# Token stage: query diagonals signalled unit by unit, one small spread of the last block's gate weights, and W2's bias multiplied from the gate rows

### Which function is being tuned?

```python
# attention over t = tokens of one image, xn = normed t, feature by feature
scores = einsum('bti,btj->btij', Q, K) / 8            # Q, K, V = xn @ W + b
t = t + einsum('btij,btj->bti', softmax(scores), V)
logits = xf @ gate_w + gate_b                    # xf: normed tokens, (N, 64)
probs = softmax(logits)
top2_vals, top2_idx = top_k(probs, 2)
cw = zeros((N, 8)).at[arange(N)[:, None], top2_idx].add(top2_vals)
out = 0
for e in range(8):
    h = gelu(xf @ W1[e] + b1[e], approximate=False)   # (N, 128)
    out += cw[:, e:e+1] * (h @ W2[e] + b2[e])         # (N, 64)
t = t + out
```

### What was edited?

Four things are done. `qd` is signalled once per unit, by GpSimd and by VectorE for the first group, and TensorE waits for the unit that it takes. The last block's gate weights go to a buffer of their own, `last_gates`, by one transfer that reads the 128 used values of each expert only (128 partitions x 8 pieces of 512 bytes, 512 KB), in place of four transfers of 512 KB. The transfer and the buffer `gt_f` are gone: W2's bias, laid out on the host by place (`by_place`, 32 rows by 256 columns), is multiplied with `g_rows` straight into `out_ps`, ahead of the transposes, which now accumulate on it. For that `g_rows` has two buffers, and the copy into it waits for the transposes two blocks back.

```diff
--- before.py
+++ after.py
@@ -1017,7 +1017,7 @@
         w_1 = sb("w_1", [TP, E, EH])
         w_1b = sb("w_1b", [EH, E])
         w_2 = sb("w_2", [EH, E, C])
-        w_2b = sb("w_2b", [E, C])
+        w_2b = sb("w_2b", [4 * E, NT * C])
         two_ident = sb("two_ident", [TP, C])
         half_power = tokens_in.half_power
         unread = sb("unread", [TP, 1])
@@ -1062,9 +1062,9 @@
         g_sum = sb("g_sum", [TP, 2, NT])
         g_p = sb("g_p", [TP, NT, E])
         g_w = sb("g_w", [TP, E, 2, 2])
-        g_rows = sb("g_rows", [4 * E, TP])
-        gt_f = sb("gt_f", [E, 2, BT])
+        g_rows = sb("g_rows", [4 * E, 2, TP])
         gates = sb("gates", [EH, E // 2, 2, 2, 2 * TP])
+        last_gates = sb("last_gates", [EH, E, TP])
         he = sb("he", [EH, E, 2, 2 * TP])
         mo = sb("mo", [TP, BT])
         o_sb = sb("o_sb", [TP, 2, NT, C])
@@ -1119,8 +1119,7 @@
         s_vt = sem("vt_filled")
         s_vs = sem("vst_ready")
         s_pr = sem("prep_step")
-        s_qd = sem("qd_ready")
-        s_qf = sem("first_unit_qd_ready")
+        s_qd = sem("unit_qd_ready")
         s_sc = sem("scores_filled")
         s_ex = sem("exp_done")
         s_r = sem("sums_filled")
@@ -1140,8 +1139,8 @@
         s_he = sem("hidden_gelu")
         s_moe = sem("moe_filled")
         s_gst = sem("gates_stored")
-        s_gf = [sem(f"gate_rows_loaded{i}") for i in range(2)]
         s_gld = [sem(f"gates_spread{i}") for i in range(E // 2)]
+        s_lg = sem("last_gates_spread")
         s_hg = sem("hidden_gated")
         s_wt = sem("gate_weights_transposed")
         s_wc = sem("gate_weights_copied")
@@ -1199,20 +1198,22 @@
             for c in range(NTB + 1):
                 if c < NTB:
                     sp.wait_ge(s_wc, c + 1)
-                    sp.dma_start(g_dram[c].rearrange("(r t) -> r t", t=TP), g_rows[:]).then_inc(s_gst, 16)
+                    sp.dma_start(g_dram[c].rearrange("(r t) -> r t", t=TP), g_rows[:, c % 2]).then_inc(s_gst, 16)
                     sp.wait_ge(s_gst, 16 * (c + 1))
-                    spread_gates(c, 0)
-                    wait(sp, s_moe, E * (c - 1))
-                    sp.dma_start(gt_f[:, c % 2], g_dram[c].rearrange("(e t) -> e t", t=BT)).then_inc(s_gf[c % 2], 16)
-                    spread_gates(c, 1)
-                    spread_gates(c, 2)
+                if c == NTB - 1:
+                    src = g_dram[c:c + 1].rearrange("o (e s t) -> o e s t", e=E, t=TP)[:, :, 0, :]
+                    sp.dma_start(last_gates[:], src.to_broadcast([EH, E, TP])).then_inc(s_lg, 16)
+                elif c < NTB:
+                    for i in range(3):
+                        spread_gates(c, i)
                 if c >= 2:
                     store_out(c - 2)
-                if c < NTB:
+                if c < NTB - 1:
                     spread_gates(c, 3)
             store_out(NTB - 1)
             for i in range(E // 2):
-                sp.wait_ge(s_gld[i], 16 * NTB)
+                sp.wait_ge(s_gld[i], 16 * (NTB - 1))
+            sp.wait_ge(s_lg, 16)
             for k in range(2):
                 sp.wait_ge(s_st[k], 16 * ((NTB + 1 - k) // 2))
 
@@ -1303,9 +1304,7 @@
                 if n == 0:
                     pe.wait_ge(s_tsf, NTB)
                     pe.wait_ge(s_thf, NTB)
-                    pe.wait_ge(s_qf, 1)
-                elif k == 0 or n == 1:
-                    pe.wait_ge(s_qd, q + 1)
+                pe.wait_ge(s_qd, n + 1)
                 for r in range(4):
                     if n == 0 and r == 2:
                         pe.wait_ge(s_g1, 2 * NTB)
@@ -1385,11 +1384,9 @@
                     wait(pe, s_mo, c)
                     if c == 0:
                         pe.wait_ge(s_at, 3 * NG)
-                    pe.wait_ge(s_gf[c % 2], 16 * (c // 2 + 1))
-                    mm(moe_ps[0:C, 0:n], w_2b[:], gt_f[:, c % 2, 0:n], True, False)
                 cols = slice(e % 2 * C, e % 2 * C + C)
                 src = he[:, e, 0:halves(c), 0:pairs(c) * TP]
-                i = mm(moe_ps[cols, 0:n], w_2[:, e, :], src, e == 1, e >= E - 2)
+                i = mm(moe_ps[cols, 0:n], w_2[:, e, :], src, e < 2, e >= E - 2)
                 i.then_inc(s_moe, 1)
 
             def gate_transposes(c):
@@ -1397,12 +1394,14 @@
                 mm(misc[0:4 * E, 0:TP], g_w[:].rearrange("p e h j -> p (e h j)"), ident[:]).then_inc(s_wt, 1)
 
             def out_transposes(c):
-                pe.wait_ge(s_mo, c + 1)
                 wait(pe, s_o, c)
                 if c == 0:
                     pe.wait_ge(s_y, NU)
+                pe.wait_ge(s_wc, c + 1)
+                mm(out_ps[:, 0:columns(c) * C], g_rows[:, c % 2], w_2b[:, 0:columns(c) * C], True, False)
+                pe.wait_ge(s_mo, c + 1)
                 for l in range(columns(c)):
-                    i = mm(out_ps[:, l * C:(l + 1) * C], mo[:, place(l):place(l) + TP], two_ident[:])
+                    i = mm(out_ps[:, l * C:(l + 1) * C], mo[:, place(l):place(l) + TP], two_ident[:], False, l == columns(c) - 1)
                 i.then_inc(s_ot, 1)
 
 
@@ -1531,8 +1530,9 @@
 
             def gate_copies(c):
                 act.wait_ge(s_wt, c + 1)
-                wait(act, s_gst, 16 * c)
-                A(g_rows[:], misc[0:4 * E, 0:TP], ACT.Copy).then_inc(s_wc, 1)
+                wait(act, s_gst, 16 * (c - 1))
+                wait(act, s_ot, c - 1)
+                A(g_rows[:, c % 2], misc[0:4 * E, 0:TP], ACT.Copy).then_inc(s_wc, 1)
 
             def moe_copy(c):
                 n = halves(c) * pairs(c) * TP
@@ -1672,18 +1672,15 @@
                 V.tensor_tensor(m_a[:, 0:n], own, over_c(k_cut[:, 0, 0:n]), ALU.mult).then_inc(s_pr, 1)
                 V.tensor_tensor(m_b[:, 0:n], own, over_c(k_cut[:, 1, 0:n]), ALU.mult).then_inc(s_pr, 1)
                 dve.wait_ge(s_pr, s + 5)
-                wait(dve, s_qd, q)
+                wait(dve, s_qd, GU * q)
                 V.tensor_tensor(zq[:, 0:n], m_a[:, 0:n], m_b[:, 0:n], ALU.min).then_inc(s_pr, 1)
 
             def first_diagonals():
 
                 dve.wait_ge(s_pr, PRS)
                 for k in range(GU):
-                    i = V.tensor_tensor(qd[:, 0, k], zq[:, k].unsqueeze(1).to_broadcast([TP, 8, C]),
-                                        slot[:, 0].unsqueeze(2).to_broadcast([TP, 8, C]), ALU.mult)
-                    if k == 0:
-                        i.then_inc(s_qf, 1)
-                i.then_inc(s_qd, 1)
+                    V.tensor_tensor(qd[:, 0, k], zq[:, k].unsqueeze(1).to_broadcast([TP, 8, C]),
+                                    slot[:, 0].unsqueeze(2).to_broadcast([TP, 8, C]), ALU.mult).then_inc(s_qd, 1)
 
             def collect(n):
 
@@ -1769,9 +1766,13 @@
                 c, e = divmod(k, E)
                 n = pairs(c) * TP
                 dve.wait_ge(s_he, k + 1)
-                dve.wait_ge(s_gld[e // 2], 16 * (c + 1))
                 v = he[:, e, 0:halves(c), 0:n]
-                V.tensor_tensor(v, v, gates[:, e // 2, e % 2, 0:halves(c), 0:n], ALU.mult).then_inc(s_hg, 1)
+                if c == NTB - 1:
+                    dve.wait_ge(s_lg, 16)
+                    V.tensor_tensor(v, v, last_gates[:, e:e + 1], ALU.mult).then_inc(s_hg, 1)
+                else:
+                    dve.wait_ge(s_gld[e // 2], 16 * (c + 1))
+                    V.tensor_tensor(v, v, gates[:, e // 2, e % 2, 0:halves(c), 0:n], ALU.mult).then_inc(s_hg, 1)
 
 
 
@@ -1867,9 +1868,8 @@
                 pool.wait_ge(s_pr, PRS * (q + 1))
                 wait(pool, s_sc, 2 * GU * (q - 1))
                 for k in range(units(q)):
-                    i = nc.gpsimd.tensor_tensor(qd[:, q % 2, k], zq[:, k].unsqueeze(1).to_broadcast([TP, 8, C]),
-                                                slot[:, 0].unsqueeze(2).to_broadcast([TP, 8, C]), ALU.mult)
-                i.then_inc(s_qd, 1)
+                    nc.gpsimd.tensor_tensor(qd[:, q % 2, k], zq[:, k].unsqueeze(1).to_broadcast([TP, 8, C]),
+                                            slot[:, 0].unsqueeze(2).to_broadcast([TP, 8, C]), ALU.mult).then_inc(s_qd, 1)
 
             pool.wait_ge(s_const, CONSTS)
             pool.wait_ge(s_init, EARLY_MEMSETS)
@@ -1902,6 +1902,14 @@
         tokens_in = TokenInputs(nc, ctx, sem)
         conv_stage(nc, d, samp_dram, px_dram, sem, tokens_in)
         token_stage(nc, d, samp_dram, g_dram, out, sem, tokens_in)
+
+
+def by_place(b2):
+
+    rows = np.zeros((E, 2, 2, NT, C), np.float32)
+    for l in range(NT):
+        rows[:, l % 2, l // 2, l] = b2
+    return rows.reshape(4 * E, NT * C)
 
 
 def laid_out(inp):
@@ -1939,7 +1947,7 @@
         "w_1": np.concatenate([f["W1"].transpose(1, 0, 2).reshape(C, E * EH)] * 2),
         "w_1b": f["b1"].T,
         "w_2": f["W2"].transpose(1, 0, 2).reshape(EH, E * C),
-        "w_2b": f["b2"],
+        "w_2b": by_place(f["b2"]),
     }
 
 
```

### Where does the old version spend its time?

The page is one execution under the profiler, slowest core; times in us unless marked ns, Lnnn a source line. Parts: engine busy times, 40 slices in busy tenths (PEclk is TensorE's granted clock), DMA queues, the critical chain, the costliest instruction groups (busy, mean ns, idle before and its releaser), DMA issues. The chain is left out here.

```text
span 1280.3 us, 26009 instructions; the slowest of 8 cores (1269.1 to 1280.3 us)
## 1 busy us (share of the span) xinstructions
PE 1169.4 (91%) x9169; PEld 975.7 (76%) x9169; DVE 1135.3 (89%) x4090; ACT 1034.7 (81%) x1090; POOL 722.1 (56%) x867
## 2 busy tenths in 40 slices
PE   5899899898999899899999999999988899988898
PEld 3788889888989899899998898999977533333444
DVE  7699999999999999999999999999978477888774
ACT  3899898898988898898998899999943477776565
POOL 2899988987889785455555555555544132331000
PEclk9999999999999999999999999999988599998798
DMA  1999899686898788787887579889930000000455
GB/s 39 217 236 247 237 249 251 212 235 210 235 242 242 211 236 234 225 236 214 246 230 226 188 212 250 217 241 236 233 80 3 1 1 1 1 1 2 134 195 165
DMA packets 67995, 226.31 MB, mean 177 GB/s; under 512 B 24193, under 2 KB 26331, under 8 KB 67859
## 3 DMA queue, kind: packets, MB, share of 16 engines
q1 hardware_dynamic: 67864, 224.64, 64.1%
HBM read 221.09 MB, written 3.53 MB: 175 GB/s over the span
## 5 line engine op out<-in xcount | busy, mean ns | idle before, releaser
L517 PE MATMUL t_ps<-tab,hx 112*124 112x116 f32 (+1 forms) x7200 | 826.9, 275 | 57.9 <-DVE acc L861 54.5
L517 PEld LDWEIGHTS t_ps<-tab,hx 112*124 112x124 f32 (+1 forms) x7200 | 806.7, 190 | 86.6 <-DVE acc L861 70.9
L861 DVE CUSTOM_DVE_ANT_0 t_ps<-t_ps,hy 124x261 f32<-124x261 f32 (+1 forms) x1600 | 635.5, 461 | 36.2 <-PE t_ps L517 34.7
L628 ACT ACTIVATE ab<-ab,hat_bias 112x1488 f32<-112x1488 f32 (+1 forms) x336 | 453.7, 1402 | 6.4 <-DMA ab<-px_dram 6.2
L904 POOL TENSOR_TENSOR dy<-iota_y,py 128x522 f32<-128x522 f32 x224 | 221.5, 989 | 256.5 <-DVE hx L813 256.0
L861 DVE DVE_READ_ACCUMULATOR2_ANT acc<- 124x1 f32 (+1 forms) x1600 | 222.6, 139 | 0.0
L813 DVE TENSOR_SCALAR hx<-ab 112x1488 f32<-112x1488 f32 (+1 forms) x224 | 210.2, 938 | 7.2 <-POOL hy L928 5.7
L928 POOL TENSOR_TENSOR hy<-dy,mask 128x522 f32<-128x522 f32 x224 | 213.1, 973 | 2.5 <-DVE hx L813 2.0
L618 ACT ACTIVATE dy<-dy 128x1044 f32<-128x1044 f32 (+1 forms) x112 | 109.3, 976 | 48.6 <-POOL dy L904 48.5
L636 ACT ACTIVATE hx<-ab 112x1488 f32<-112x1488 f32 (+1 forms) x112 | 146.5, 1308 | 0.0
L1467 ACT ACTIVATE e<-s_ps 128x1024 f32<-128x1024 f32 x98 | 95.0, 1021 | 39.8 <-PE s_ps L1222 39.8
(11 more groups left out here) (163 smaller groups left out, 854.4 us busy)
## 6 DMA issues: line engine op xcount, KB each, us to landing
ab<-px_dram SPq DMA_DIRECT2D x192, 651.0 KB, 7.5
ab<-px_dram SPq DMA_DIRECT2D x144, 504.0 KB, 8.0
gates<-g_dram SPq DMA_DIRECT2D x28, 512.0 KB, 6.7
px_dram<-px_raw SPq DMA_DIRECT2D x4, 279.0 KB
x_in<-in_x_dram SPq DMA_DIRECT2D x6, 128.0 KB, 9.2
s_in<-samp_dram SPq DMA_DIRECT2D x6, 128.0 KB, 10.0
out_dram<-o_sb SPq DMA_DIRECT2D x6, 128.0 KB, 6.3
px_dram<-px_raw SPq DMA_DIRECT2D x3, 216.0 KB
```

Of the source, the lines that this page charges most:

```text
L517: i = nc.tensor.matmul(t_ps[0:m, n % 2, p, 0:YC], hx[:, g % 2, first:first + m], tab[:, g * YC:(g + 1) * YC], start=True, stop=True)
L628: nc.scalar.activation(v, v, ACT.Abs, bias=hat_bias[:, 0:1]).then_inc(s_ab, 1)
L861: i = V.tensor_tensor_reduce(out=tv, in0=tv, in1=hy[0:m, g % 2, l], scale=1.0, scalar=0.0, op0=ALU.mult, op1=ALU.add, accum_out=acc[0:m, g ...
```

### What were the times without the change?

| | us |
|---|---|
| median of three runs | 1283.75 |
| lowest, highest | 1282.81, 1283.87 |
| span of the profiled execution, slowest core | 1280.3 |
| spans of the eight cores | 1269.1 to 1280.3 |
| TensorE matmul busy | 1169.4 (91%) |
| VectorE busy | 1135.3 (89%) |
| ScalarE busy | 1034.7 (81%) |
| GpSimd busy | 722.1 (56%) |

### What happened to the run time?

New time over old: 0.9951, so close to no change.

| | before | changed | ratio, 95% interval |
|---|---|---|---|
| first measurement, median us | 1283.28 | 1276.92 | 0.9951 (0.9937 to 0.9965) |
| again, beside two of the experiments, on one chip | 1281.74 | 1277.02 | 0.9962 (0.9947 to 0.9977) |

The changed kernel is faster by 6.4 us in the first measurement and by 4.7 us in the second. The forecast counted from 1283.75 us, a median of three runs; with a fourth the kernel before has the 1283.28 us of the table. A difference given with "plus or minus" is one of two means, with its 95% interval, and can differ by up to 0.7 us from that of the two medians.

A forecast was written before the change was run, and what follows sets the result against it. In the expert blocks TensorE, VectorE and the gate spreading were held nearly level, at the very end the last spread alone bound; 2.5 + 1.2 + 3.3 = 7.0 us gave 1276.7 us, range 1272.5 to 1281.2.

The forecast's parts named there:

- attention 2.5: Attention units: releasing query diagonals unit by unit removes TensorE's 4.1 us of waits; 2.5 us counted, VectorE being close behind.
- expert blocks 1.2: Six full expert blocks: moving the bias product saves 0.5 us net each, 3.2 us; 1.2 us counted, VectorE awaiting spread gates.
- end 3.3 us: Last block: one 512 KB transfer lands in 4.05 us, at 1268.7; hidden multiplications and Gelus then bind near 1272; 3.3 us gained.
- the direction: Whole kernel: faster by over 0.2%, chance 0.88; within 0.09, slower 0.03.
- strongest way to fail: End: last spread's 1,024 pieces of 512 bytes take 14 us, VectorE eats the other gains; about 1287 us, no own chance.

### Why was the prediction right in its sum, and wrong in its parts?

It forecast 1276.7 us and the time was 1276.92 us, 6.4 us less than before. Timed again on another chip, the change gave 4.7 us, ratio 0.9962 (0.9947 to 0.9977). Of its three terms (attention 2.5, expert blocks 1.2, end 3.3 us) the first was wrong altogether, the second rather too small and the third too large. Measured one by one they give 0, 2.0 and 2.0 us, so the errors did not cancel: 4.0 us are explained and 7.0 were forecast. That the forecast came within 0.2 us of the first measurement is luck; the direction, and two of the three mechanisms, are not.

**The main cause.** The gain is TensorE's time taken out of the head of the expert blocks, and the smaller transfer ahead of the end, in about equal parts as far as the intervals tell. With the bias product put back at the head of the block, a kernel was 2.0 us (plus or minus 1.7) slower than one that differed in nothing else, and 2.3 us (plus or minus 0.9) by its cores' spans. With the last block's four transfers put back it was 2.0 us (plus or minus 0.9) slower. Together, measured on two chips, they make 4.0 of the 4.7 us of the second measurement, and the rest is within the intervals. That rest is also all that is left for the second buffer of `g_rows`, which no run isolates.

**Attention (predicted 2.5 us, found none).** The step: TensorE waits 4.1 us for GpSimd's diagonals, so a signal for each unit gives most of it back. The waits did go, from nine of 4.1 us to one of 1.0 us on the slowest core, but the stage from the first to the last product of scores took 165.9 us before and 165.8 us after, averaged over the cores. With the signal by group alone put back, the waits were back at 4.0 us and the stage took 166.4 us, just as the kernels with a signal by unit on that chip (166.4 to 166.6 us). An effect of half a microsecond would be lost among cores that lie 2 us apart; 2.5 us would not. The page shows what took the wait's place. These are the matmuls of the scores, before and changed (busy, mean ns | idle before them, and what ended most of it):

```profile
L1222 PE MATMUL s_ps<-qd,kst 32*128 32x512 f32 x392 | 78.3, 688 | 5.8 <-POOL qd L1870 4.1
```

```profile
L1223 PE MATMUL s_ps<-qd,kst 32*128 32x512 f32 x392 | 78.8, 682 | 4.5 <-ACT e L1466 4.3
```

The matmuls had waited 4.1 us for the diagonals and 0.2 us for ScalarE's exponentials; now they wait 4.3 us for the exponentials, and their idle time is 4.5 us instead of 5.8. The wait for the diagonals was a short piece of a loop over scores, exponentials, sums and VectorE's reductions: in the chain of waits of 100 us of attention before the change, scores have 29.8%, sums 22.3%, the reduction on VectorE 9.4% and the exponentials 7.2%, and no diagonal stands among the larger parts. What ended the wait last in nine places was the diagonal, and right behind it stood the exponential. A wait's total tells what a wait ended on, not how far behind the next reason stands.

**Expert blocks (predicted 1.2 us, found 2.0 to 2.3).** The step took the bias product at its price at full clock, 1.07 us (one float32 product, which the trace shows as two records), counted 0.5 us net a block, and kept 1.2 us in all, since the loop through the gates doesn't shrink. By the times alone, 2.0 us plus or minus 1.7, that isn't refuted; by the cores' spans, 2.3 plus or minus 0.9, the term was too small. What it had wrong is the place: the gain isn't spread over six blocks. In the two kernels that differ only in the place of the bias the blocks between the first and the last took 55.1 and 55.3 us. In the first block the bias product costs more than 1.07 us: it takes 1.96 us there, since TensorE's granted clock stands at the lower of its two levels (1.2 of 2.4 GHz) behind the end of attention. The kernel before, TensorE on its slowest core:

```profile
1192.38 2.08 PE L1222 MATMUL fc_c<-nt_c,w 64*128 64x256 f32 x8
1194.38 1.96 PE L1222 MATMUL moe_ps<-gt_f,w_2b 8*64 8x512 f32 x2
1196.28 1.98 PE L1222 MATMUL moe_ps<-he,w 128*64 128x512 f32 x4
1198.18 0.64 PE L1222 MATMUL misc<-ident,g_w 128*32 128x128 f32 x2
```

and the changed kernel:

```profile
1190.29 2.08 PE L1223 MATMUL fc_c<-nt_c,w 64*128 64x256 f32 x8
1192.30 2.48 PE L1223 MATMUL moe_ps<-he,w 128*64 128x512 f32 x4
1196.00 0.41 PE L1223 MATMUL misc<-ident,g_w 128*32 128x128 f32 x2 [1.22 <-DVE g_w L1761]
```

The product is gone, TensorE gets to a pause of 1.22 us, and the transpose behind it takes 0.41 us, as at the upper level, where it had taken 0.64 us. The first block, from the last scores to the first copy of a sum, fell from 27.1 to 25.8 us, and with the product put back it took 26.9 us, against 25.9 in the kernel that differed in that alone. The tail may have given another 0.8 us, 12.5 us against 11.7, but single cores scatter by about 1 us there.

In a block at full clock there was little to win, as the prediction said. One block of the kernel before, in the chain of waits of its slowest core, is TensorE without a gap (some of its pieces; 11.85 us from copy to copy):

```profile
1235.50 1.03 PE out_ps L1222 x8
1236.53 2.01 PE moe_ps L1222 x6
1238.54 0.34 PE misc L1222 x2
1238.88 1.06 PE fc_c L1222 x8
...
1245.28 1.06 PE moe_ps L1222 x4
```

The same core of the changed kernel has the store and the spread of the gates in the chain in its place, 11.75 us from copy to copy:

```profile
1232.38 0.69 ACT he L1466
1233.07 0.14 ACT g_rows L1466
...
1233.22 1.40 DMA g_dram<-g_rows
...
1234.64 4.26 DMA gates<-g_dram
```

The product over 256 columns that took the other's place lasts 0.69 us, more than the half of 1.07 that the prediction took. So 0.4 us (1.07 less 0.69) left TensorE and 0.1 us left the block: the loop through the gates stood right behind. The other way that loop is no stop. With an extra product of 1.07 us in each block the same block took 12.48 us on seven of eight cores, 0.73 us longer, and the kernel lost 4.5 us (plus or minus 1.8), about all that the change had gained.

**The load of the rows was not the cause.** A rival reading was that the load of the eight rows stood in the way of the spreads. With the load kept and its result unread, the kernel took 1277.35 us, and VectorE waited 9.1 us a core for the large spreads. A kernel on that chip without the load, which had the diagonals signalled by group, took 1278.85 us and waited as long. With the load kept in both, the product at the head still cost its 2.0 us, and TensorE never waited for the rows: not once on any of the eight cores with the product put back.

**The end (predicted 3.3 us, found 2.0).** The mechanism is as predicted: one transfer issued right behind the store, and not a fourth one 3 us later. The term mis-sized is the transfer's landing. The prediction took the 4.05 us of a spread of the same 512 KB in pieces of 4 KB, but this one comes in pieces of 512 bytes, and it took 5.3 to 6.3 us. With the eight rows stored side by side, so that the same bytes come in 128 pieces of 4 KB, it landed after 3.6 to 3.9 us (5.1 to 5.8 in the changed kernel beside it) and the kernel was 1.7 us (plus or minus 0.7) faster. TensorE's products then ended last, as the prediction had them behind a landing after 4.05 us. The prediction had named the pieces as its strongest way to fail, with a landing after 14 us; no run shows that figure, and the pieces cost about 1.5 us.

The Trainium skill, "DMA: Bandwidth & Descriptors", section "Specifications", gives 512 bytes as the least size of a transfer that runs at line rate. This case bears that out only in part: from issue to landing the same 512 KB took about 1.5 us longer in pieces of 512 bytes than in pieces of 4 KB.

**What stays open.** The blocks between the first copy and the last took 55.8 us before and 53.8 us in the first profile of the changed kernel, 54.3 us in its second, and 55.1 to 55.5 us in three kernels on the other chip, with the bias in either place (57.9 with the extra product). Part of the difference of the first measurement, 6.4 us against 4.7, lies there, and one profiled execution of each kernel doesn't tell it from chance. Of the 2.3 us between the spans of the two profiled executions that differ only in the place of the bias, 0.8 lies ahead of attention, where the kernels do the same. How TensorE's busy time and its clock hang together wasn't isolated either.

### What carries over to other kernels?

Price an instruction at the clock of the stretch in which it runs, and look for what stands right behind it: a wait that ended last nine times can be worth nothing, and a product taken from an engine that is level with a loop is worth only the distance to that loop (0.1 us of 0.4 here), while one added is not held back by it (0.73 us of 1.07). When several experts' or rows' values are to be spread over the partitions, store them side by side first; a transfer of the same bytes in larger pieces lands sooner. A sum that comes out right is no proof of its terms: average each stage over all cores, and time each part alone.

### What did the runs show of the hardware?

TensorE's granted clock stayed low longer in the kernels with a further product at the head of the blocks. The time at the lower level (1.2 GHz), worked out from the granted clock in steps of 1 us and averaged over the eight cores of one profiled execution:

| us at the lower level | 1180 to 1206 us | 1206 to 1250 us |
|---|---|---|
| before | 11.5 | 2.1 |
| bias product put back | 11.5 | 1.7 |
| extra product | 13.4 | 5.9 |
| changed | 6.8 | 0.0 |
| changed, second chip | 8.9 | 0.0 |
| changed, rows still loaded | 7.7 | 0.4 |
| changed, diagonals signalled by group | 7.2 | 0.4 |
| changed, last block by four transfers | 7.7 | 0.4 |
| changed, pieces of 4 KB | 10.7 | 0.4 |

The three kernels with a product at the head of the blocks lead in both columns, though the last row shows that the first one varies by 4 us without any change there. In the second stretch 14 of their 24 cores were at the lower level for a time, and 4 of the 48 cores of the other six kernels. In the kernels without the extra product, each of the ten falls that began in this stretch came with a pause of TensorE of 0.5 to 1.5 us. The kernel before, on core 4, where TensorE stood still for 1.13 us until VectorE had its gates:

```profile
1230.99 1.10 PE L1222 MATMUL out_ps<-two_ident,mo 128*128 128x64 f32 x8
1233.22 1.26 PE L1222 MATMUL moe_ps<-gt_f,w_2b 8*64 8x512 f32 x2 [1.13 <-DVE he L1774]
1234.41 2.51 PE L1222 MATMUL moe_ps<-he,w 128*64 128x512 f32 x4
...
1238.09 2.08 PE L1222 MATMUL fc_c<-nt_c,w 64*128 64x256 f32 x8
```

The granted clock was 1.00 up to 1233 us and 0.50 from 1234 to 1240. The hidden product (`fc_c`) took 2.08 us instead of 1.13, and that block 16.8 us where its neighbours took 11 to 14.

A pause is not needed, though. In the kernel with the extra product 12 of 13 falls in this stretch came with no idle time of TensorE over 0.1 us in the 8 us before. On its core 0 TensorE was busy, as far as the modelled ends of its products tell, in all of the 28 us from 1206 to 1234, and the granted clock was 0.88; it fell twice, 1.6 and 1.3 us after the start of an extra product (1207.51 and 1221.52 us). Whether that product's time or its shape (8 rows of weights) matters no run tells.

The Trainium skill, "TensorE: Matmul & The Clock Gate", section "What's actually happening", says: "the default state is throttled, and activity releases the throttle." In these traces the kernels in which TensorE had more to do at the start of the experts stayed at the lower level longer, and the clock fell on a core whose TensorE shows no pause, so busy time alone doesn't explain the clock.
